# A graph-attention period with TensorE's visits in pairs and the first projections a graph ahead

## The edit

`RING` is reordered and the first two projections, H0 and H1, join the transposes T as tasks for graph i+2 (`AHEAD`). TensorE makes visits 0 and 1 and visits 4 and 5 back to back; the gaps are now after visits 1, 2, 3 and 5. The den and bk transposes stand behind H2, all four gate projections, C and the three T stand between visits 3 and 4, and H0 and H1 behind visit 5. ScalarE, VectorE and GpSimd get new orders to match, and the load of layer 3's weights is issued inside the period before the one that uses them.

```diff
-RING = (("den", 0), ("H", 0), ("bk", 0), ("bk", 1), ("bk", 2), ("H", 1), ("H", 2), ("H", 3), ("HT", 0), ("HT", 1),
-        ("HT", 2), ("D", 0), ("Z", 0), ("C", 0), ("Z", 1), ("Z", 2), ("Z", 3), ("T", 0), ("T", 1), ("T", 2))
+AHEAD = (("T", 0), ("T", 1), ("T", 2), ("H", 0), ("H", 1))
+RING = (("H", 2), ("den", 0), ("bk", 0), ("bk", 1), ("bk", 2), ("H", 3), ("HT", 0), ("HT", 1), ("HT", 2), ("D", 0),
+        ("Z", 0), ("C", 0), ("Z", 1), ("Z", 2), ("Z", 3)) + AHEAD
...
# SyncE, period
+                    if next_layer is not None:
+                        sp.wait_ge(task_free, (i + 1) * NTASK + TASK["Z", 3] + 1)
+                        weights_in(next_layer)
...
-                        period(base + 14, 0, 13, True, 0, 1)
-                        sp.wait_ge(task_free, (base + B) * NTASK)
-                        weights_in(2)
+                        period(base + 14, 0, 13, True, 0, 1, 2)
...
# TensorE, task
-                g = i + 2 if kind == "T" else i + 1
+                g = i + 2 if key in AHEAD else i + 1
...
                     if key == ("H", 0):
+                        pe.wait_ge(w_in, 32 * weights_of[0])
                         pe.wait_ge(task_free, g * NTASK + TASK["T", 2] + 1)
...
# TensorE, period
                     attend(i, s, 0)
+                    attend(i, s, 1)
                     if not nxt:
                         pe.wait_ge(task_free, (i + 1) * NTASK)
-                    tasks(*RING[0:5])
-                    attend(i, s, 1)
-                    tasks(*RING[5:11])
+                    tasks(*RING[0:9])
                     attend(i, s, 2)
-                    tasks(*RING[11:12])
+                    tasks(("D", 0))
                     attend(i, s, 3)
-                    tasks(*RING[12:14])
+                    tasks(*RING[10:18])
                     attend(i, s, 4)
-                    tasks(*RING[14:16])
                     attend(i, s, 5)
-                    tasks(*RING[16:20])
+                    tasks(*RING[18:20])
...
# ScalarE, period
-                    tasks(*RING[0:5])
                     open_gate(i, s)
+                    tasks(*RING[0:2])
                     copy_acc(i, 0)
-                    tasks(*RING[5:6])
+                    tasks(*RING[2:9])
                     if prev:
                         exps(i - 1)
-                    tasks(*RING[6:12])
+                    tasks(("D", 0))
                     copy_acc(i, 1)
-                    tasks(*RING[12:14])
+                    tasks(("Z", 0), ("C", 0))
+                    if nxt == 2:
+                        normalize(i + 2, s)
+                    tasks(("Z", 1))
                     if nxt:
                         convert_mask(i + 1, 1 - s, 0, loads(i + 1 + off, 1 - s))
-                    if nxt == 2:
-                        normalize(i + 2, s)
-                    tasks(*RING[14:16])
+                    tasks(("Z", 2), ("Z", 3))
                     if nxt:
                         convert_mask(i + 1, 1 - s, 1, None)
+                    tasks(*AHEAD[:KC])
                     copy_acc(i, 2)
                     copy_den(i)
-                    tasks(*RING[16:20])
+                    tasks(*AHEAD[KC:])
...
# VectorE, period
                     weights(i, s, 0)
                     weights(i, s, 1)
+                    weights(i, s, 2)
+                    if prev:
+                        invert_dens(i - 1)
+                    weights(i, s, 3)
                     if nxt == 2:
                         stats(i + 2, s)
-                    if prev:
-                        invert_dens(i - 1)
-                    weights(i, s, 2)
-                    weights(i, s, 3)
-                    if prev:
-                        finish(i - 1, 1 - s)
                     if nxt:
                         dmax(i, s)
                     weights(i, s, 4)
                     weights(i, s, 5)
+                    if prev:
+                        finish(i - 1, 1 - s)
...
# GpSimd, period
                     skip_product(i, s)
+                    skip_sum(i, s)
+                    if nxt:
+                        values(i + 1, 1 - s)
                     if prev:
                         result(i - 1, 1 - s, off)
-                    skip_sum(i, s)
                     if nxt:
+                        bias_z(i + 1, 1 - s)
                         add_h(i + 1, 1 - s)
-                        values(i + 1, 1 - s)
-                        bias_z(i + 1, 1 - s)
```

More of the change, by code:

```diff
@@ L31 @@
 TO_SOURCE = [r - DROWS if DROWS <= r < DROWS + Q else r for r in range(32)]
-RING = (("den", 0), ("H", 0), ("bk", 0), ("bk", 1), ("bk", 2), ("H", 1), ("H", 2), ("H", 3), ("HT", 0), ("HT", 1),
-        ("HT", 2), ("D", 0), ("Z", 0), ("C", 0), ("Z", 1), ("Z", 2), ("Z", 3), ("T", 0), ("T", 1), ("T", 2))
+AHEAD = (("T", 0), ("T", 1), ("T", 2), ("H", 0), ("H", 1))
+RING = (("H", 2), ("den", 0), ("bk", 0), ("bk", 1), ("bk", 2), ("H", 3), ("HT", 0), ("HT", 1), ("HT", 2), ("D", 0),
+        ("Z", 0), ("C", 0), ("Z", 1), ("Z", 2), ("Z", 3)) + AHEAD
 NR = len(RING)
-TASK = {key: n for n, key in enumerate(RING[17:] + tuple(k for k in RING[:17] if k[0] not in ("den", "bk")))}
+TASK = {key: n for n, key in enumerate(AHEAD + RING[:1] + RING[5:15])}
 NTASK = len(TASK)
@@ L246, in walk, with gat_periods @@
             gat(B, 2, B)
-        def gat_periods(eng, first, layers, pre, period, drain, new_layer, new_hbias):
+        def gat_periods(eng, first, layers, pre, period, drain, new_weights=None, new_zbias=None, new_hbias=None):
             pre(first)
@@ L258, in gat_periods @@
                 if layer < layers - 1:
+                    if new_weights is not None:
+                        new_weights()
                     period(base + B - 2, 0, True, 2)
-                    new_layer(base + B, layer + 1)
+                    if new_zbias is not None:
+                        new_zbias()
                     period(base + B - 1, 1, True, 2)
                     period(base + B, 0, True, 2)
-                    new_hbias(base + B + 1, layer + 1)
+                    if new_hbias is not None:
+                        new_hbias()
             end = first + layers * B
@@ L340, in load_x, with period @@
                     sp.dma_start(xin[:, s], nodes(src[k])).then_inc(x_in[s], 16)
-                def period(i, s, prev, nxt, k2, k3):
+                def period(i, s, prev, nxt, k2, k3, next_layer=None):
                     late_v(i, s)
@@ L435, in _ @@
             pe.sem_inc(m_out_done, 1)
+            weights_of = [0]
             def free_bank(i, pos, prev):
@@ L450, in free_bank @@
                 else:
-                    g = i + 2 if RING[p][0] == "T" else i + 1
+                    g = i + 2 if RING[p] in AHEAD else i + 1
                     pe.wait_ge(task_free, g * NTASK + TASK[RING[p]] + 1)
@@ L515, in turn_back @@
                 if drained:
-                    if pos >= 2 and pos != 3:
+                    if n and pos >= 3:
                         pe.wait_ge(back_free, (i - 1) * NBACK + BACK[RING[pos - 2]] + 1)
@@ L531, in pre @@
                 def pre(i):
+                    weights_of[0] += 1
                     if i:
@@ L534, in pre @@
                         pe.wait_ge(m_out_read, B * NT + 1)
[L535 to L539, removed]
+                    for key in AHEAD:
+                        task(i - 2, 0, key, False, key in AHEAD[:KC])
+                    for key in RING:
                         if key not in BACK:
                             task(i - 1, 1, key, False)
-                    for n in range(KC):
-                        task(i - 1, 1, ("T", n), False)
                 def period(i, s, prev, nxt):
@@ L550, in tasks @@
                                     turn_back(i, s, key, True, not nxt)
-                            elif nxt == 2 or nxt and key[0] != "T":
+                            elif nxt == 2 or nxt and key not in AHEAD:
                                 task(i, s, key, prev)
                     attend(i, s, 0)
+                    attend(i, s, 1)
                     if not nxt:
                         pe.wait_ge(task_free, (i + 1) * NTASK)
-                    tasks(*RING[0:5])
-                    attend(i, s, 1)
-                    tasks(*RING[5:11])
+                    tasks(*RING[0:9])
                     attend(i, s, 2)
-                    tasks(*RING[11:12])
+                    tasks(("D", 0))
                     attend(i, s, 3)
-                    tasks(*RING[12:14])
+                    tasks(*RING[10:18])
                     attend(i, s, 4)
-                    tasks(*RING[14:16])
                     attend(i, s, 5)
-                    tasks(*RING[16:20])
+                    tasks(*RING[18:20])
                 def drain(i, s):
@@ L572, in drain, with new_weights @@
                         turn_back(i + 1, 1 - s, key, True, True)
-                def new_layer(i, layer):
-                    pe.wait_ge(w_in, 96)
```

(20 more changed lines are left out.)

## What the kernel has to compute

```python
h = jnp.maximum(_layernorm(x, axis=-1), 0.0)
x = x + gat(h, adj, W, b, w_src, w_dst, H_w, H_b)

def gat(feat_in, adj, W, b, w_src, w_dst, H_w, H_b):
    h = jnp.einsum('bnd,ade->bane', feat_in, W)
    th = jnp.tanh(h)
    attn_src = jnp.einsum('bane,aeo->bano', th, w_src)
    attn_dst = jnp.einsum('bane,aeo->bano', th, w_dst)
    attn = attn_src + jnp.swapaxes(attn_dst, 2, 3)
    attn = jnp.where(attn >= 0, attn, 0.2 * attn)
    attn = jnp.where(~adj[:, None, :, :], jnp.float32(-999.0), attn)
    attn = jax.nn.softmax(attn, axis=-1)
    feat_out = jnp.einsum('banm,bame->bane', attn, h) + b
    feat_out = jnp.swapaxes(feat_out, 1, 2).reshape(feat_in.shape[0], feat_in.shape[1], -1)
    feat_out = jax.nn.elu(feat_out)
    gate = jax.nn.sigmoid(feat_in @ H_w.T + H_b)
    return gate * feat_out + (1.0 - gate) * feat_in
```

## Baseline

| what | value |
|---|---|
| median of 3 runs | 3463.11 us (3456.76 to 3464.11) |
| the profiled execution's own time | 3462.71 us |
| its span in the profile | 3460.9 us |
| TensorE matmul busy | 3231.0 us (93%) |
| VectorE busy | 2747.5 us (79%) |
| ScalarE busy | 1779.3 us (51%) |
| GpSimd busy | 1684.8 us (49%) |
| mean granted TensorE clock | 0.986 of full speed |
| TensorE busy from 2000 to 3460 us (GAT layers 2 and 3) | 1378.80 us of 1460.00 |
| VectorE busy in the same stretch | 1294.12 us |

### Its profile

One profiled execution on the slowest core, in us unless ns is written; L12 is line 12 of the kernel. 1 busy time (PEld: TensorE's weight loads), 2 busy tenths in 40 slices (PEclk: granted clock), 3 DMA queues, 4 the chain that ended last, 5 costly groups with the idle time before them and its releaser, 6 DMA issues.

```text
span 3460.9 us, 56766 instructions
## 1 busy us (share of the span) xinstructions
PE 3231.0 (93%) x18528; PEld 1542.6 (45%) x18528; DVE 2747.5 (79%) x5099; ACT 1779.3 (51%) x3249; POOL 1684.8 (49%) x924
## 2 busy tenths in 40 slices
PE   6999999986999999999999799999999999999996
PEld 3444444433555555555555344444443444444442
DVE  4998999984667667767676398999888999988986
ACT  3445445434666566666665254454544445454552
POOL 3556566652333333333333245666655566665555
PEclk9999999997999999999999899999999999999998
DMA  2233333212000100010010223332223333222331
GB/s 104 96 116 116 116 116 116 93 67 85 31 31 31 61 31 31 31 61 31 31 45 23 102 108 117 116 116 91 95 102 133 119 117 116 92 95 102 116 104 65
DMA packets 136247, 291.31 MB, mean 84 GB/s; under 512 B 7008, under 2 KB 115936, under 8 KB 117664
## 3 DMA queue, kind: packets, MB, share of 16 engines
q1 hardware_dynamic: 130096, 280.11, 23.3%
q10 hardware_dynamic: 6000, 9.54, 0.8%
HBM read 238.11 MB, written 51.51 MB: 84 GB/s over the span
## 4 chain that ended last, share of the span: by engine, by line
PE 63%; DVE 6%; issue 3%; ACT 3%; DMA 0%; POOL 0%; DVEq 0%; POOLq 0%; SPq 0%; ACTq 0%
PE bank L472 13%; PE bank L502 9%; PE bank L505 8%; PE bank L604 7%; PE bank L637 5%; PE bank L616 5%; DVE wts L1031 5%; PE bank L625 4%; PE bank L597 4%; PE bank L647 4%; PE bank L527 2%; PE bank L466 1%; PE bank L478 1%; ACT hb L723 1%; PE bank L482 1%
## 5 line engine op out<-in xcount | busy, mean ns | idle before, releaser
L1031 DVE SCALAR_TENSOR_TENSOR wts<-vb,ucol,bank 128x512 f32<-128x512 f32 x2304 | 1528.8, 738 | 128.4 <-PE bank L505 110.2
L472 PE MATMUL bank<-wcat,hnT 128*128 128x384 f32 x2304 | 805.7, 496 | 3.3 <-ACT hnT L719 1.6
L502 PE MATMUL bank<-wts,negm 128*32 128x512 f32 x4608 | 680.8, 603 | 63.7 <-DVE wts L1031 55.8
L505 PE MATMUL bank<-wts,negm 128*3 128x512 f32 x4608 | 673.0, 596 | 0.0
L472 PEld LDWEIGHTS bank<-wcat,hnT 128*128 128x128 f32 x2304 | 419.9, 190 | 412.0 <-issue 127.1
L1321 POOL TENSOR_SCALAR hn<-ex,rinv 128x512 f32<-128x512 f32 x384 | 265.3, 692 | 672.0 <-DVE rinv L1133 408.8
L1141 DVE COPY wts<-bank 128x512 f32<-128x512 f32 x384 | 260.4, 679 | 174.3 <-PE bank L625 173.9
L1239 POOL TENSOR_TENSOR gate<-zb,zbias 128x1536 f32<-128x1536 f32 x48 | 167.8, 3496 | 409.4 <-ACT zb L727 409.4
L913 ACT ACTIVATE ex<-o,nmax 128x512 f32<-128x512 f32 x384 | 275.8, 718 | 151.4 <-DVE nmax L1125 136.1
L1125 DVE CUSTOM_DVE_ANT_0 o<-bank,negm 128x512 f32<-128x512 f32 x384 | 263.7, 687 | 65.8 <-PE bank L616 46.3
L505 PEld LDWEIGHTS bank<-wts,negm 128*3 128x3 f32 x4608 | 133.1, 86 | 362.6 <-issue 362.6
(11 more groups left out here) (97 smaller groups left out, 4365.4 us busy)
## 6 DMA issues: line engine op xcount, KB each, us to landing
vb<-vd SPq DMA_DIRECT2D x144, 1024.0 KB, 8.2
out<-res SPq DMA_DIRECT2D x64, 768.0 KB, 9.6
xin<-out SPq DMA_DIRECT2D x44, 768.0 KB, 8.7
maskb<-adj_t SPq DMA_DIRECT2D x48, 256.0 KB, 5.6
res<-out SPq DMA_DIRECT2D x16, 768.0 KB, 4.6
xin<-x SPq DMA_DIRECT2D x14, 768.0 KB, 8.8
maskb<-adj SPq DMA_DIRECT2D x16, 256.0 KB, 6.3
xin<-out ACTq DMA_DIRECT2D x4, 768.0 KB, 6.5
```

Of the source, the lines that this page charges most:

```text
L472: last = nc.tensor.matmul(bank[:, 0:D], hnT[:, c, n * P:(n + 1) * P], wcat[:, c, cols], start=c == 0, stop=c == KC - 1)
L502: nc.tensor.matmul(acc[32 * q:32 * q + 32, :], vals[:, s, t, Q * g + q, :], wts[:, v % 2, tt, q, :], start=t == 0, stop=t == NT - 1, tile_ ...
L505: last = nc.tensor.matmul(den[32 * q:32 * q + GROUPS, :], dden[:, s, t, Q * g + q, 2 - g:5 - g], wts[:, v % 2, tt, q, :], start=g == 0 and ...
L1031: last = nc.vector.scalar_tensor_tensor(out=wts[:, v % 2, tt, q, :], in0=vb[:, Q * g + q, :], scalar=ucol[:, s, t, Q * g + q:Q * g + q + 1 ...
```

## Expected

TensorE was taken to set the pace: 1.7 us added against 1.36 removed, +0.34 us a period, +16 us over about 46 periods, less 4 us for weights: 3463 + 12 = 3475 us, range 3405 to 3510 us.

## Measured

Run time stayed within half a per cent, up by 0.39%.

The changed kernel takes 3476.91 us (median of 6 runs, 3473.64 to 3480.82) against 3463.44 us for the kernel before: a ratio of 1.0039, 95% interval 1.0027 to 1.0051. It is 13.5 us slower. The profiled execution spans 3476.5 us against 3460.9.

A forecast was written before the change was run, and what follows sets the result against it.

The forecast's parts named there:

- The two added waits: TensorE at bk2 and T2, behind ScalarE's accumulator copy and second mask conversion: about 0.6 and 1.1 us added a period.
- The wait for the weights of visit 4: TensorE's wait for VectorE's weights once a period, 0.7 us, counted as nearly all gone because they are ready earlier.
- The waits among the HT transposes: TensorE's two waits of about 0.25 us a period there, counted as mostly gone once exponentials leave the HT evictions.
- The switches: TensorE's changes from full-array tasks to 32-column visits: two of six visits no longer follow a task, 0.26 us removed.
- The ends of the stages: Only the single wait for layer 3's weights was counted, 4.2 us, mostly going: 4 us off the whole.
- The strongest way to the other side: ScalarE ahead at bk0 and T0, both new waits under 0.2 us: period loses about 1 us, 3415 us; faster: chance 0.37.

## Looking back

### Why the total came out right and the period did not

**Main cause.** The changed kernel is 13.5 us slower because ScalarE's new order puts two steps ahead of evictions that TensorE is waiting for: the second mask conversion (1.11 us) ahead of T0's, and the copy of the accumulator (0.60 us) ahead of bk0's. TensorE then sits idle for 0.87 us at T2, the third input transpose, and 0.81 us at bk2, the third block of the turn-back, in every period. With the mask conversion moved behind T alone the kernel took 3433.47 us, with the copy moved behind the turn-back alone 3457.1 us, and with both 3411.42 us, 1.5% under the kernel before. In this case a few lines in the program order of an engine that is busy for 51% of the span decided between 0.4% slower and 1.5% faster. The Trainium skill says, in "PSUM — Partial Sum Buffer", section "Engine vs sequencer instructions", that ScalarE's queue is strictly first in, first out. The timeline agrees: at T0 ScalarE turns to the eviction at 2662.56 us, only when the mask conversion begun at 2661.52 is nearly through, though T0's transposes began at 2660.93.

**The two added waits: right in place and in sum.** The prediction put 0.6 us at bk2 and 1.1 us at T2, 1.7 together; idle times of 0.81 and 0.87, 1.68 together, were measured, so the sum is as good as it is because one size was too small and the other too large by the same 0.2 us. In the period they are worth 0.5 and 1.0 us by the runs that moved the steps back, since 0.3 us at bk2 is the turn of two banks and stays.

**The wait for the weights of visit 4: right.** It was 0.7 us a period and is gone.

**The waits among the HT transposes: wrong.** This is the step that failed in the sum of the period, which grew by 0.86 us and not by the 0.34 us forecast. The prediction counted most of 0.5 us a period as removed, because ScalarE's exponentials no longer stand among those evictions. They were not what TensorE waited for: the waits are 4.3 and 4.3 us over 17 periods before and after alike. The last block of HT0 needs H3 evicted (0.49 us), and HT2 needs HT0's bank, whose eviction takes 0.6 us; neither depends on where the exponentials stand.

**The switches: nearly even.** Two of six visits no longer follow a full-array task. That made the visits 0.4 us a period cheaper, more than the 0.26 us predicted. The eight projections became 0.2 us dearer, which the prediction left out: one behind a visit or behind transposes costs 2.05 to 2.15 us in the chain of waits, against 1.95 us for one behind den in the old order.

**The ends of the stages: left out, but for 4 us; that the total was met is luck.** The prediction laid its 0.34 us on some 46 ordinary periods, took 4 us off for the weights of layer 3, and came to 3475 us. An ordinary period grew by 0.86 us, from 46.16 to 47.02, which is 37 us over 43 periods, and the kernel still took 3476.91 us because the ends of the stages gave back 21 us. The two errors cancel.

At the start of layer 0 TensorE sat idle for 4.09 us before the first visit, waiting for weights; in the changed kernel H0 and H1 (4.11 us) fill that time, and the second graph comes 3.9 us earlier. The start of layer 2 shows the same, with 4.14 us of idle time before. In the last period of layer 3 the longest wait for weights was 6.51 us and is now 2.15 us, all of them together went from 8.2 to 6.4 us, and the end after the last score rows is 3.6 us shorter. The change from layer 2 to layer 3 went from 51.95 us to an ordinary 47.03 us. Of that, 4.22 us were TensorE's wait for the load of layer 3's weights. The gain is not due to where the load is issued: with that part alone in the old kernel the issue came at the same moment and TensorE waited 5.4 us for it. In the changed kernel the load is issued at 2661.65 us, lands 5.2 us later, and the first projection that needs it comes at 2670.79 us, behind T and two visits. TensorE's wait for it was moved as well, from ahead of the period's first visit to that projection; which of the two counts stays open, though visit 0 and den (3.57 and 0.59 us) would have filled most of 4.22 us in the old order too.

Behind these idle times of 4.09, 4.14 and 4.22 us the granted clock fell to its lower level, 1.2 GHz, for a while, and the visit that followed took 5.26 to 5.27 us in place of 3.57; in the changed kernel the clock was 1.00 in these places. Summed over the ends, TensorE was busy about 8 us less for the same number of matmuls. So by this estimate about 8 of the 21 us are clock and the rest idle time. What the ends gave was read from the traces and not taken apart by runs, apart from the weights' load.

**The strongest way to the other side** was that ScalarE would run ahead enough to hide both waits, with 3415 us. It did not, but with both steps moved behind the evictions the kernel took 3411.42 us. That is near 3415 us by other terms: the period fell by 0.62 us against the old kernel and not by about 1 us, 27 us in all, and the ends gave the other 25.

### What to carry to other kernels

When a faster engine's order is rebuilt, rebuild the order of the engine that frees its buffers with the same care: an eviction that the pacing engine waits for goes ahead of any step whose result is needed later, however short, and each step should be asked who needs it and when. A wait that stands in the trace should be followed to the very instruction that ends it before a change is credited with its removal. And a software pipeline has starts, changes of stage and ends that are not ordinary periods; here they were worth 21 us against 37 us in the periods, so they belong in the sum.

### What the hardware showed unexpectedly

The same VectorE instruction, the first step of ELU (128x1536, both inputs in SBUF), took 4.4 us before and 1.75 us after. The view of that line after gives its duration in ns as minimum, median and maximum:

```profile
L1048 DVE SCALAR_TENSOR_TENSOR ex<-ex,o x48: 1742/1746/1757, 131.2 to 3465.4; 128x1536 f32<-128x1536 f32 x48
```

Before, its median was 4442 ns. It ran from 2630.43 to 2634.87 us there, beside a GpSimd product that had begun at 2629.81 and ended at 2633.25; only 1.62 us of it lie behind that end. In the new order GpSimd waits for this very step, so nothing runs beside it. The cost moved to another place: a 128x4 addition of VectorE that took 0.17 us in every instance before has a median of 1.41 us after. One instance and the GpSimd instruction beside it:

```profile
2645.84 1.39 DVE L1010 TENSOR_SCALAR veps<-mv 128x4 f32<-128x4 f32 x1
```

```profile
2643.73 3.47 POOL L1253 TENSOR_TENSOR o<-o,hbias 128x1536 f32<-128x1536 f32 x1
```

The two end within 0.03 us of each other. The weights on VectorE (L1036), which read one input from PSUM, show no such stretch: 738 ns on average in both kernels. The Trainium skill says in "SBUF — State Buffer", section "Who interferes with whom", that a VectorE instruction with two SBUF inputs contends with a GpSimd instruction that reads SBUF, and one with at most one SBUF input does not, outside the modes that use both ports. The ELU step and the weights agree with it by their times. For the short addition, which reads one tensor in SBUF, the same section says that `tensor_scalar` can enter such a mode, in which whoever issues first gets the shared ports for the whole instruction; its time fits that, but no trace shows the mode, and no run here moved the GpSimd instruction alone. VectorE's busy time fell from 2747.5 to 2681.4 us by the change. Both stretched instructions stand ahead of the reduction of the score rows (dm), at which VectorE waited for TensorE all the same, 1.2 us a period before and 1.55 us behind an addition that took 1.41 us after, so they are in none of the sums above.
